# Cross-attention and FFN on one core: the prologue, the first batch's projections and the tail reordered

**Profile.** How to read it: one execution, slowest core, us unless ns; L and a number is a source line. 1 busy time by engine, 2 the same in 40 slices (tenths; PEclk the granted TensorE clock), 3 DMA queues, 4 the chain that set the end, 5 groups by cost and what they waited for, 6 DMA issues and landing times.

```text
span 801.8 us, 13486 instructions
## 1 busy us (share of the span) xinstructions
PE 743.9 (93%) x4578; PEld 375.2 (47%) x4578; DVE 471.9 (59%) x952; ACT 591.9 (74%) x663; POOL 16.5 (2%) x21
## 2 busy tenths in 40 slices
PE   6588899999999999999999999999999999988886
PEld 3433344364434734456443644347344564433575
DVE  4441376357844677256763578446772566727776
ACT  2288688967888678885889678886789858889421
POOL 0000000000000000000000000000000000000000
PEclk9799999999999999999999999999999999999988
DMA  7786389334880379514792349703794146930100
GB/s 238 140 196 158 70 172 188 98 54 123 176 175 26 52 175 186 136 26 108 148 182 85 52 124 185 162 26 52 177 189 105 26 127 127 178 93 1 53 27 29
DMA packets 42702, 93.15 MB, mean 116 GB/s; under 512 B 11056, under 2 KB 23856, under 8 KB 39472
## 3 DMA queue, kind: packets, MB, share of 16 engines
q1 hardware_dynamic: 42672, 92.78, 52.6%
HBM read 38.21 MB, written 4.19 MB: 53 GB/s over the span
## 4 chain that ended last, share of the span: by engine, by line
issue 95%; PE 3%; DVE 1%; POOL 0%; POOLq 0%; DVEq 0%
PE bank L384 1%; PE slot L373 1%; PE slot L384 0%; POOL rstd L282 0%; DVE h_parts L990 0%; DVE ctx_s L996 0%; DVE xn L996 0%; DVE ctx_s L1007 0%; POOLq L284 0%; DVE ctx_s L859 0%; PE bank L329 0%; DVE h_parts L988 0%; DVE xn L1007 0%; POOLq L282 0%; DVE flag L1187 0%
## 5 line engine op out<-in xcount | busy, mean ns | idle before, releaser
L733 ACT ACTIVATE probs<-slot 128x1024 f32<-128x1024 f32 x512 | 487.7, 1027 | 88.6 <-PE slot L349 68.4
L360 PE MATMUL bank<-probs,v_aug 128*32 128x512 f32 x2048 | 239.6, 597 | 0.0
L349 PE MATMUL slot<-q_stack,k_stack 64*128 64x512 f32 x1024 | 191.0, 454 | 27.0 <-ACT probs L733 18.5
L349 PEld LDWEIGHTS slot<-q_stack,k_stack 64*128 64x128 f32 x1024 | 83.9, 185 | 176.9 <-ACT probs L733 129.5
L360 PEld LDWEIGHTS bank<-probs,v_aug 128*32 128x32 f32 x2048 | 56.5, 109 | 123.2 <-issue 99.7
L743 ACT ACTIVATE hf<-slot,b_s,alpha 128x512 f32<-128x512 f32 x64 | 49.0, 777 | 57.4 <-DVE h_parts L990 47.2
L373 PE MATMUL slot<-x_parts,w_sign 128*128 128x512 f32 x256 | 74.0, 421 | 0.0
L314 PE MATMUL bank<-wv,ctx_s 128*128 128x256 f32 x256 | 67.1, 402 | 0.0
L307 PE MATMUL bank<-ctx_s,wk 128*128 128x512 f32 x112 | 53.5, 600 | 9.8 <-DVE k_split L885 9.8
L384 PEld LDWEIGHTS slot<-w_sign,h_parts 128*128 128x128 f32 x448 | 59.7, 191 | 5.9 <-DVE h_parts L990 2.4
L384 PE MATMUL slot<-w_sign,h_parts 128*128 128x256 f32 x448 | 62.3, 286 | 0.0
(11 more groups left out here) (116 smaller groups left out, 527.6 us busy)
## 6 DMA issues: line engine op xcount, KB each, us to landing
k_stack<-k_split SPq DMA_DIRECT2D x192, 128.0 KB, 4.5
q_stack<-q_split SPq DMA_DIRECT2D x256, 64.0 KB, 2.7
k_stack<-k_split SPq DMA_DIRECT2D x128, 64.0 KB, 2.3
stage<-in_mask SPq DMA_DIRECT2D x16, 512.0 KB, 4.1
xnT<-in_mask SPq DMA_DIRECT2D x16, 512.0 KB, 5.7
ctx_s<-in_ctx_t SPq DMA_DIRECT2D x7, 1024.0 KB, 4.9
xn<-in_x SPq DMA_DIRECT2D x9, 512.0 KB, 3.6
y<-in_x SPq DMA_DIRECT2D x7, 512.0 KB, 4.7
```

What stands on the lines that cost most here:

```text
L349: last = nc.tensor.matmul(slot[e % 3][:, a * S:(a + 1) * S], k_stack[ROWS * a:ROWS * (a + 1), p, kc * P:(kc + 1) * P], q_stack[ROWS * a:RO ...
L360: last = nc.tensor.matmul(bank[g % 2][32 * h:32 * h + 32, :], v_aug[:, kc, g % 2, (g // 2) * GH + h, :], probs[:, e % 8, (h % 2) * S:(h % ...
L733: nc.scalar.activation(probs[:, e % 8, :], slot[e % 3][:], ACT.Exp, scale=SCALE).then_inc(exp_done, 1)
```

**Starting point.**

- median of 3 runs: 802.79 us (801.65 to 806.68)
- profiled execution, its time / its span: 803.6 us / 801.8 us
- PE busy: 743.9 us (93%)
- ACT busy: 591.9 us (74%)
- DVE busy: 471.9 us (59%)
- PE busy from 0 to 34.7 us, mean granted clock: 19.51 us, 0.92
- PE busy from 34.7 to 120 us, mean granted clock: 77.91 us, 0.97
- PE busy in each 100 us from 120 to 420 us, clock: 97.54 to 97.55 us, 1.00
- PE busy from 745 to 802 us, mean granted clock: 42.76 us, 0.87

**Reference program.**

```python
def layer(x, ctx, mask):                            # x (8,512,256), ctx (8,1024,256)
    xn = layernorm(x)
    q, k, v = heads(xn @ Wq.T + bq), heads(ctx @ Wk.T + bk), heads(ctx @ Wv.T + bv)
    p = softmax(q @ k.T / 4 + mask, axis=-1)        # (8,16,512,1024)
    x = x + merge(p @ v) @ Wo.T + bo
    h = gelu(layernorm(x) @ binarize(w1).T + b1)    # exact gelu, 1024 hidden
    return x + h @ binarize(w2).T + b2
```

**Patch.** The prologue gets twelve matmuls on a constant tile ahead of its K projections and twelve ahead of the first scores, whose results nothing reads. K's low parts come ahead of the copies of the transposed x, the first two V pieces ahead of Q; group 0 of K is stacked whole, and half of Q's group 0 is issued from ScalarE's queue. In the first batch, the next batch's context is loaded earlier and its K and Q pieces are spread among the scores. In all batches the third K piece's low part stands ahead of the reciprocal. In the tail, ScalarE makes the cast of each GELU output, two such splits stand ahead of the second-to-last output, the last layer norm's statistics come in two parts, and the last batch's mask counts move forward.

```diff
-            sp.wait_ge(k_lo, 2)
-            stack_k(0, slice(0, S))
             sp.wait_ge(k_lo, 4)
-            stack_k(0, slice(S, T))
+            stack_k(0)
             sp.wait_ge(q_lo, 2)
-            stack_q(0)
-            sp.wait_ge(tx_ready, 2)
+            stack_q(0, range(2))
             load_x(1, xn, x_loaded)
             stack(1)
             sp.wait_ge(alpha_ready, 2)
@@ -200,10 +197,12 @@
             sp.dma_start(bo_s[:], bo_row).then_inc(ffn_loaded, 16)
             sp.dma_start(b2_s[:], b2_row).then_inc(ffn_loaded, 16)
             stack(2)
+            sp.wait_ge(v_ready, NV)
+            load_ctx(1)
             stack(3)
...
-                if not first:
+                if first:
+                    pe.wait_ge(ctx_loaded, 16 * n + 16)
+                    project_k(0, bank[0])
+                else:
...
-                if not first:
+                if first:
+                    pe.wait_ge(k_lo, 4 * n + 5)
+                else:
...
+                if first:
+                    pe.wait_ge(q_lo, 2 * n + 3)
+                    project_q(1, bank[1])
+                    scores(n, 44)
+                    scores(n, 45)
+                    pe.wait_ge(q_lo, 2 * n + 4)
+                    project_k(1, bank[1])
...
                 for e in range(46, 48):
                     scores(n, e)
                 for j in range(20, 23):
                     values(n, j)
+                if first:
+                    pe.wait_ge(k_lo, 4 * n + 6)
+                    project_k(2, bank[1])
...
+            pe.wait_ge(mean_w_set, 1)
+            for m in range(12):
+                nc.tensor.matmul(bank[0][:, 0:P], mean_w[:], mean_w[:], start=True, stop=True)
             pe.wait_ge(wk_loaded, 16)
             pe.wait_ge(ctx0_loaded[0], 16)
             project_k(0, half_slot(0, 0))
...
-            transpose_x(0, bank[0])
-            transpose_x(1, bank[1])
+            for c in range(CT):
+                transpose_x(c, half_slot(2, c))
+            pe.wait_ge(wv_loaded, 32)
+            project_v(0, bank[1])
+            project_v(1, bank[0])
             pe.wait_ge(wq_loaded, 16)
             pe.wait_ge(tx_taken, 2)
             project_q(0, half_slot(2, 0))
             project_q(1, half_slot(2, 1))
-            pe.wait_ge(wv_loaded, 32)
-            project_v(0, bank[1])
-            project_v(1, bank[0])
-            pe.wait_ge(mean_w_set, 1)
             pe.wait_ge(abs_ready, 1)
             pe.wait_ge(k_lo, 4)
             for half in range(2):
-                mean_w2(half, half_slot(0, half))
+                mean_w2(half, half_slot(1, half))
+            for m in range(12):
+                nc.tensor.matmul(half_slot(0, 0)[:, 0:P], mean_w[:], mean_w[:], start=True, stop=True)
             pe.wait_ge(alpha_taken, 2)
...
+            def high(p, m):
+                act.wait_ge(gelu_done, HC * p + m + 1)
+                if m >= 2:
+                    act.wait_ge(h_used, (HC - 1) * p + m - 1)
+                nc.scalar.copy(hh[:, m % 2, :], hf[:, m % 2, :]).then_inc(hh_ready, 1)
+
             def iteration(n, p, first, last):
                 if first:
                     exps(n, 0, 4)
                     act.wait_ge(w2_used, 1)
-                    exps(n, 4, 41)
+                    exps(n, 4, 35)
+                    stacks_built(n)
+                    k_high(n + 1, 0, bank[0])
+                    exps(n, 35, 41)
...
-                    stacks_built(n)
+                    if not first:
+                        stacks_built(n)
                     q_high(n + 1, 0, bank[1])
...
+                if first:
+                    q_high(n + 1, 1, bank[1])
+                    exps(n, 44, 46)
                     k_high(n + 1, 1, bank[1])
-                if not first and not last:
-                    for m in range(2, HC):
...
+                    exps(n, 46, 48)
                     k_high(n + 1, 2, bank[1])
-                    exps(n, 46, 64)
...
-            q_high(0, 0, half_slot(2, 0))
-            q_high(0, 1, half_slot(2, 1))
             act.wait_ge(w2_loaded, 16)
             for half, to in enumerate((y, xn2)):
                 last = nc.scalar.activation(to[:].rearrange("p m c -> p (m c)"), w2t_raw[:, half, :], ACT.Abs)
             last.then_inc(abs_ready, 1)
+            q_high(0, 0, half_slot(2, 0))
+            q_high(0, 1, half_slot(2, 1))
+            act.wait_ge(q_lo, 2)
+            for r in range(2, 4):
+                for odd in range(2):
+                    act.dma_start(q_stack[ROWS * odd + DH * r:ROWS * odd + DH * (r + 1), 0:2, :].bitcast(F32),
+                                  q_split[DH * odd:DH * (odd + 1), 1, :, :]).then_inc(stack_ready[0], 16)
             nc.scalar.activation(act_idle, zero[:], ACT.Exp)
             iteration(0, None, True, False)
...
             act.wait_ge(acc_taken, NG * NB)
             for m in range(HC - 1):
                 gelu(NB - 2, m)
+                high(NB - 2, m)
...
+            high(NB - 2, HC - 1)
             for m in range(HC):
                 if m < 2:
                     act.wait_ge(h_split, HC * (NB - 1) + m - 1)
                 gelu(NB - 1, m)
+                if m == 0:
+                    act.wait_ge(h_used, (HC - 1) * (NB - 1))
+                elif m == 1:
+                    act.wait_ge(f_ready, NB - 1)
+                high(NB - 1, m)
...
+            def low(b, m):
+                dve.wait_ge(hh_ready, HC * (b - (NB - 2)) + m + 1)
+                nc.vector.tensor_tensor(hl[:, m % 2, :], hf[:, m % 2, :], hh[:, m % 2, :].bitcast(F32), ALU.subtract
+                                        ).then_inc(h_split, 1)
+
...
             norm_x(0, 1)
-            for c in range(CT):
-                take_x(0, c, bank[c], wait_q=False)
             dve.wait_ge(const_loaded, 48)
             for k in range(4):
                 k_low(0, k, half_slot(k // 2, k % 2))
+            for c in range(CT):
+                take_x(0, c, half_slot(2, c), wait_q=False)
             for t in range(CT):
                 q_low(0, t, half_slot(2, t))
-            dve.wait_ge(wv_loaded, 32)
-            take_v(0, 0, bank[1])
-            take_v(0, 1, bank[0])
             dve.wait_ge(w1_loaded, 32)
             for half, raw in enumerate((hf, attnT)):
                 done(nc.vector.tensor_reduce(alpha1[:, half * ST:(half + 1) * ST],
@@ -1039,12 +1085,15 @@
                                              AX.X, ALU.add, apply_absolute_value=True))
             settle()
             done(nc.vector.tensor_scalar(alpha1[:], alpha1[:], 1.0 / D, None, ALU.mult))
+            for half in range(2):
+                take_alpha2(half, half_slot(1, half))
+            dve.wait_ge(wv_loaded, 32)
+            take_v(0, 0, bank[1])
+            take_v(0, 1, bank[0])
...
+                if last:
+                    count_mask(n, 0)
+                    count_mask(n, 1)
...
+                if not last:
+                    k_low(n + 1, 2, bank[1])
+                else:
+                    split_y(p, 0, bank[1])
                 reciprocals(n, 1)
-                if not last:
-                    k_low(n + 1, 2, bank[1])
-                else:
-                    split_y(p, 0, bank[1])
...
-                count_mask(n, 0)
-                count_mask(n, 1)
+                if not last:
+                    count_mask(n, 0)
+                    count_mask(n, 1)
                 if not last:
                     take_v(n + 1, 1, bank[0], n)
+                if last:
+                    count_mask(n, 2)
+                    count_mask(n, 3)
...
-            split_h(n - 1, 0)
-            split_h(n - 1, 1)
+            low(n - 1, 0)
+            low(n - 1, 1)
             reciprocals(n, 3, second_half, rsum_last)
             normalise(1, second_half, 1, rsum_last)
             take_o(n, 0, bank[0], y_last)
-            split_h(n - 1, 2)
-            split_h(n - 1, 3)
+            low(n - 1, 2)
+            low(n - 1, 3)
+            dve.wait_ge(o_taken, 2 * n + 1)
+            statistics(y_last, range(2))
             take_o(n, 1, bank[1], y_last)
-            split_h(n - 1, 4)
             dve.wait_ge(o_taken, 2 * n + 2)
-            layernorm(xn2_last, y_last, 2 * NB, xn2_ready)
-            split_h(n - 1, 5)
+            statistics(y_last, range(2, ST))
+            variances()
+            low(n - 1, 4)
+            scale(xn2_last, y_last, 2 * NB, xn2_ready)
+            low(n - 1, 5)
             for c in range(CT):
                 split_y(n, c, bank[c])
-            split_h(n - 1, 6)
-            split_h(n - 1, 7)
+            low(n - 1, 6)
+            low(n - 1, 7)
+            low(n, 0)
+            low(n, 1)
             output(n - 1)
-            dve.wait_ge(h_used, (HC - 1) * n)
-            split_h(n, 0)
-            split_h(n, 1)
+            low(n, 2)
             add_b2(n, y_last)
-            split_h(n, 2)
-            split_h(n, 3)
+            low(n, 3)
             check_sums(n, 1, scratch_last)
...
```

(117 more changed lines are left out.)

**Forecast.** The prediction took TensorE (93% busy) to bound the kernel almost everywhere; start, batches and tail summed to 22 to 24 us, less some lost, giving 781 us, range 773 to 791.

**Effect.** Change in run time: -2.6%.

The changed kernel takes 782.92 us (median of 4 runs, 778.05 to 783.15) against 802.22 us for the kernel before on the same chips (4 runs, 800.78 to 806.68). The ratio formed from all runs is 0.9736, 95% interval 0.9682 to 0.9790 (the two medians alone give 0.9759): faster, by 19.3 us between the medians. The profiled execution took 782.75 us, with a span of 781.0 us against 801.8 us.

A forecast was written before the change was run, and what follows sets the result against it.

The forecast's parts named there:

- some will be lost: Whole kernel: an unsized loss taken off the 22 to 24 us sum of the terms to reach 781 us.
- Batches: K projections in the batches: of TensorE's 9.8 us of waits for K's low part, 8 us go.
- Start: Up to the first scores: scores at 27 to 28 us, 7 us won, plus 1 to 2 us from full clock.
- Tail: After the last batch: most of three TensorE idle times (2.35, 2.02, 1.79 us) and slower matmuls removed, 6 to 7 us.
- The rival: First batch and tail: ScalarE becomes the pacer through late stacks and 16 casts, giving 808 us; chance of slower 0.02.

**Why the prediction was right.**

The forecast of 781 us lies 2 us from the measured 782.92 us, but its three terms did not come as they were sized. The main cause of the gain is order: in the batches and in the tail, work on VectorE that TensorE waits for now stands ahead of work that it does not wait for, and in the prologue Q's transfers no longer stand behind sixteen issues for K. The parts add, as far as the runs can tell. Put alone into the kernel before, the third K piece's low part ahead of the reciprocal took it from 801.93 to 794.90 us, the new tail to 794.82 us, and the new prologue to 797.66 us: 7.0 + 7.1 + 4.3 = 18.4 of the 19.3 us. By their 95% intervals the three are worth 4.7 to 9.6, 4.6 to 10.0 and 3.0 to 6.3 us. That the total came out so near is in part luck: the start kept half of what was forecast, and a tail that brought more than its term and an unpriced "some will be lost" covered that.

**Batches: 8 us forecast, 7.4 us by the traces.** The forecast was that, of TensorE's 9.8 us of waits for K's low parts, 8 go. With the one piece moved ahead of the 3.35 us reciprocal and nothing else, the waits fell to 2.5 us, and the stretch behind the first batch from 635.46 to 628.69 us: 6.8 us, one wait of 1.22 us in each of six looped batches. The wait before the projection was the whole cost, and the later reciprocal cost nothing there, because in the changed kernel's second batch it ends at 187.89 us and is first read at 192.06 us. The rest of the forecast, 2.5 us of waits in the first batch, did not go: there the reciprocal now stands between the third and fourth pieces, TensorE waits 1.53 us before values for the fourth, and its waits for pieces of K and Q rose to 3.1 us. The new places of these pieces go with 0.7 us less between one trace with them and one without, and with waits for exponentials of 3.4 us instead of 4.6 in that batch; no run tried them alone.

**Start: 8 to 9 us forecast, 4.0 us kept.** This is the term that was mis-sized most. The forecast was that, with half of Q's issues on a second queue, the first scores come at 27 to 28 us and, the engine being warm, run at full clock for 1 to 2 us more. Q's low part at 21.4 us and the issues until 24.1 us came as forecast, 8.8 us earlier than before. But the scores began only at 28.95 us. Q's issues began 6.5 us earlier, at 21.39 us, because K's issues now end at 19.94 us, ahead of Q's low part, where they had ended at 27.86, behind it. From the first of Q's issues to the scores it then took 7.56 us, where it had taken 6.87 with one queue (6.2 to 8.8 us in five traces with two queues): the second queue saved 2.3 us of issuing (2.71 us for 5.01) and nothing of it showed at the scores. A transfer of Q took 4.2 us from issue to landing (median) where it had taken 2.3, with the transfer engines 95% busy up to the scores against 69%. The Trainium skill, in "DMA: Bandwidth & Descriptors", section "Issuing engines are not separate DMA queues", says that transfers from different issuing engines run on the same DMA engines and that several issuers save issue time only. The trace agrees, with 2.3 us saved in issuing and a later landing behind it. How much of the later landing is load on these engines is settled only in part: with 1 MB of other loads moved behind Q, a transfer of Q took 3.5 us to land and the scores came 1 us earlier, which is within the spread between executions. No run put all of Q's issues back on one queue.

And the clock was not kept. The constant matmuls end 2.85 us before the scores, which ran at a granted clock of 0.50, as in the kernel before. A second stretch, from 51.4 to 55.5 us, was granted 0.60 in the changed kernel, where the kernel before had 1.00 in the same work. Together they cost 2.1 us more than the half-clock stretch of the kernel before. Without both sets of constant matmuls the kernel took 781.68 us, so they are no part of the cause. Why the second stretch falls is open: it was there in the changed kernel and with the prologue alone, and not in the execution with the casts back on VectorE, whose prologue is the same, nor in those without the constant matmuls and with the 1 MB of loads moved.

**Tail: 6 to 7 us forecast, 7.1 us by medians, 9.5 us in the two traces.** The three waits and their clock losses were named rightly, and they went: 2.35, 2.02 and 1.79 us became 0.46, 0.39 and none, and the same 222 matmuls took 36.02 us for 41.41. The traces agree among themselves: 54.92 to 55.66 us in three kernels with the old tail, 45.46 to 45.99 us in four with the new one. But the three traces of the old tail are all from executions slower than their kernel's median, by 0.8 to 2.8 us, so the medians are the better measure. What was not forecast is which edit does it. With the 16 casts of GELU outputs put back on VectorE and the new order kept, the tail took 47.79 us, against 45.92 us with all and 55.45 us before: order 7.7 us, casts 1.9 us. The waits were for attention, for the layer norm and for splits behind an output. For the first the trace shows the work that stood ahead: two mask counts, without which VectorE takes up the attention result 0.14 us behind the start of the tail instead of 2.03 us. Which share the statistics in parts and the splits ahead of the output have was not run apart; a cast of 0.42 us is a small piece of these waits.

**The rival did not come.** ScalarE as the pacer was the way to 808 us. Its casts took 0.62 us each, more than the 0.54 us put for them, but no matmul of the tail waits for the split of a GELU output by more than 0.54 us, and the exponentials did not hold the scores up more than before: TensorE's waits for them fell from 18.5 to 17.3 us in the whole kernel.

**What to carry to other kernels.**

Read, for each wait of the bounding engine, what its releaser did just before on its own queue: where that is work nobody waits for soon (a reciprocal, a mask count, an output), swapping the two gave nearly the whole wait back here (6.8 of 7.3 us in the loop), and in the tail also the clock lost behind it. The swaps on separate stretches added up here (18.4 of 19.3 us), so price each by its own wait and try each alone. Price a second issuing queue by when the last transfer lands, not by when its issues end. An earlier start is worth only what reaches the end: check what else is on the transfer engines at that time, and what clock the first matmuls get.

**What the runs showed of the hardware.**

- Tail waits of 1.79 to 2.35 us were followed by matmuls at half clock each time in the kernel before (the output projection 3.59 us for 1.99), and so were idle times of 2.70 to 4.15 us at the start in four kernels with the new prologue's order (first scores 1.65 us for 0.97); the first scores ran at full clock behind 1.80 us of idle time when 1 MB of loads was moved. Waits of 0.35 to 0.70 us in the tail were not followed by any.
- Four runs of the changed kernel differ by 5 us with the mean granted clock: 782.75 to 783.15 us at 0.990 to 0.993, 778.05 us at 0.997. Three of 16 runs of the kernel before took 806.65 to 807.25 us at 0.982, the others 801.39 to 802.49 us at 0.987 to 0.989. A part worth 2 us therefore shows in the stretch it acts on, not in the total.
- Eight 64 KB transfers of Q landed 2.3 us after their issue (median) when one queue issued them in 5.01 us with the transfer engines 62% busy, and 4.2 us after it when two queues issued them in 2.71 us with these engines 94% busy.
- The first scores came at 27.96, 28.95, 30.40 and 30.95 us in four kernels with this first batch, and the second V projection at 105.09, 106.35, 105.99 and 106.38 us: 3 us apart at the start, 1.3 us apart at the end. Of the last three, the two that started later had no second stretch at half clock.
